# Feed forward in pairs of sequences with a split f32r expansion; local attention with the normalisation ahead of the subtraction

### What is the reference?

```python
x = x + xattn(_layernorm(x), ctx)                 # 16 heads of 8
y = _layernorm(x)
for l in range(2):                                # HID = 341
    h = shift_token(y)                            # the upper 64 features come from the token before
    q, k, v = split(h @ wqkv[l], 3)               # 8 heads of 64
    q, k = rotary_xpos(l2norm(q) * qs, l2norm(k) * ksc)
    y = y + local_attention(q, k, v) @ wo[l]      # softmax over a window
    h = shift_token(y)
    h = (h - mu) / sqrt(var + 1e-5) * lg + lb
    a, g = split(h @ w1[l] + b1[l], 2)            # w1: 128 x 682
    y = y + (a * gelu(g)) @ w2[l] + b2[l]         # w2: 341 x 128
x = x + y
```

### What was edited?

The feed forward takes two sequences a step, in 16 steps a layer. The expansion is done as f32r: w1 is split once a layer into `w1r`, the transposed tokens of a pair (256 columns) each step into `hfr`, and each tile of hidden features takes three products for the gate and three for the value. A tile's two halves share one PSUM bank of four that go round. Copy, shift, gelu, gating, residual and the sum at the end work on 256 columns or two sequences at a time; the copy of the tokens now lies one step ahead of shift and statistics. The stages of the feed forward are five instead of seven steps deep. In the local attention VectorE's subtraction moves behind the normalisation.

```diff
-    F_COPY, F_SHIFT, F_STAT, F_NORM, F_UP, F_DOWN = 0, 1, 2, 3, 5, 6
+    F_COPY, F_STAT, F_NORM, F_UP, F_DOWN = range(5)
-    FB_SHIFT, FB_T, FB_UP, FB_DOWN = 4, 5, ((0, 1), (6, 7)), 3
+    FB_SHIFT, FB_T, FB_DOWN = 4, 5, 3
+    FB_UP = (0, 1, 6, 7)
+    NP = NS // 2
-        F_AT.append(at + NS)
-        at = F_AT[-1] + NS + L_AFTER_F
-    END = F_AT[-1] + NS + F_DOWN
+        F_AT.append(at + NS + F_AFTER_L)
+        at = F_AT[-1] + NP + 1
+    END = F_AT[-1] + NP + F_DOWN
+    PREP_W1 = [PREP_X + 4] + [a + PREP_UP for a in L_AT[1:]]
...
 TensorE, step_f
-                    eng.matmul(ps[:, FB_SHIFT, 0:D // 2], shiftm[:, :], ybf[:, s % RING, D // 2:D], start=True, stop=True)\
+                    eng.matmul(ps[:, FB_SHIFT, 0:D], shiftm[:, :], ybf[:, g % 2, :, D // 2:D], start=True, stop=True)\
                        .then_inc(f_sh.sem, 1)
...
+                def expand(j):
...
                     for half in (1, 0):
-                        for j in range(NJ):
-                            lo = half * HID + 128 * j
-                            mm = eng.matmul(ps[0:rows(j), FB_UP[b][half], j * 128:(j + 1) * 128],
-                                            w1[:, lo:lo + rows(j)], hTf[:, b, :], start=True, stop=True)
+                        cols = slice(half * HID + 128 * j, half * HID + 128 * j + rows(j))
+                        dst = ps[0:rows(j), bank, half * 256:(half + 1) * 256]
+                        eng.matmul(dst, w1r[:, 0, cols], hfr[:, g % 2, 0, :], start=True, stop=False)
+                        eng.matmul(dst, w1r[:, 0, cols], hfr[:, g % 2, 1, :], start=False, stop=False)
+                        mm = eng.matmul(dst, w1r[:, 1, cols], hfr[:, g % 2, 0, :], start=False, stop=True)
...
-                if active(F_SHIFT):
+                if active(F_STAT):
                     shift()
                 if active(F_UP):
-                    expand()
+                    expand(0)
+                    expand(1)
+                if active(F_NORM):
+                    tokens_T()
+                if active(F_UP):
+                    expand(2)
                 if active(F_DOWN):
                     contract()
-                if active(F_NORM):
-                    tokens_T()
...
 ScalarE, step_f: shifted, gates(0), gates(1), tokens_T, gates(2), high_part
+                def high_part():
...
+                    eng.activation(hfr[:, g % 2, 0, :], fhi[:, :].bitcast(fp32), ACT.Copy).then_inc(f_hi.sem, 1)
...
 VectorE, step_l
                 if active(L_SCORE):
                     maxima()
-                    subtract()
                 if active(L_ROT) and t > L_ROT:
                     unit_norm(t - L_ROT)
+                if active(L_SCORE):
+                    subtract()
...
 VectorE, once a layer (ScalarE copies whi to w1r[:, 0, :])
+            def prepare_up(layer, k):
...
+                    eng.tensor_scalar(whi[:, 0:2 * HID], w1[:, :].bitcast(i32), HIGH_BITS, None, ALU.bitwise_and)\
...
+                    eng.tensor_tensor(w1r[:, 1, :], w1[:, :], whi[:, 0:2 * HID].bitcast(fp32), ALU.subtract)\
...
 VectorE, step_f
-                if active(F_STAT):
-                    stats(0)
                 if active(F_NORM):
                     normalise()
                 if active(F_STAT):
-                    stats(1)
+                    stats()
+                    aggregate()
                 if active(F_UP):
                     gated(0)
                 if active(F_STAT):
-                    stats(2)
+                    variance()
                 if active(F_UP):
                     gated(1)
+                if active(F_NORM):
+                    high_part()
+                if active(F_UP):
                     gated(2)
                 if active(F_DOWN):
                     residual()
...
 GpSimd, step_f
+                def low_part():
...
+                    eng.tensor_tensor(hfr[:, g % 2, 1, :], hTf[:, :], fhi[:, :].bitcast(fp32), ALU.subtract)\
...
                 if active(F_COPY):
                     copy_y()
                 if active(F_STAT):
                     inv_std()
-                    if layer == LAYERS - 1:
-                        add_tokens()
+                if active(F_NORM):
+                    low_part()
+                if active(F_STAT) and layer == LAYERS - 1:
+                    add_tokens()
```

More of the change, by code:

```diff
@@ L172, in build @@
         oT = sb("oT", [128, INNER])
-        ybf = sb("ybf", [128, RING, D])
-        gate = sb("gate", [128, 2, NJ, 128])
-        hid = sb("hid", [128, 2, NJ, 128])
+        ybf = sb("ybf", [128, 2, 2, D])
+        gate = sb("gate", [128, NJ, 256])
+        hid = sb("hid", [128, 2, NJ, 256])
+        fst = sb("fst", [128, 2, 6])
+        fmv = sb("fmv", [128, 2, 2, 2])
+        fve = sb("fve", [128, 2, 2])
+        frstd = sb("frstd", [128, 2, 2])
+        fhi = sb("fhi", [128, 256], i32)
+        hfr = sb("hfr", [128, 2, 2, 256], f32r)
+        w1r = sb("w1r", [128, 2, 2 * HID], f32r)
         ps = ctx.enter_context(nc.psum_tensor("ps", [128, 8, 512], fp32))
@@ L230, in ht_bank, with within @@
             return LB_QK if g < 2 else LB_HT
-        def within(t):
-            return lambda lag: 0 <= t - lag < NS
+        def within(t, count=NS):
+            return lambda lag: 0 <= t - lag < count
         block = ctx.enter_context(nc.Block())
@@ L292, in load_ffn @@
             def load_ffn(layer):
[L293 to L297, removed]
+                eng.wait_ge(f_w1.sem, after(f_w1, layer * NP - 1))
+                eng.wait_ge(f_w2.sem, after(f_w2, layer * NP - 1))
+                eng.wait_ge(f_hid.sem, after(f_hid, layer * NP - 1))
+                eng.wait_ge(f_gate.sem, after(f_gate, layer * NP - 1))
+                eng.wait_ge(f_tc.sem, after(f_tc, layer * NP - 1))
+                eng.wait_ge(wf_split, 2 * layer)
                 eng.dma_start(w1[:, :], of(layer, "w1").rearrange("a d n -> d (a n)")).then_inc(wf_in, 16)
@@ L510, in project_qk @@
                         else:
-                            eng.wait_ge(f_shc.sem, after(f_shc, g - 1))
-                            eng.wait_ge(f_tc.sem, after(f_tc, g - 1))
+                            eng.wait_ge(f_shc.sem, after(f_shc, layer * NP - 1))
+                            eng.wait_ge(f_tc.sem, after(f_tc, layer * NP - 1))
                     for c in range(2):
@@ L633, in step_f @@
             def step_f(layer, t):
-                active = within(t)
+                active = within(t, NP)
                 def shift():
-                    s = t - F_SHIFT
-                    g = layer * NS + s
+                    g = layer * NP + t - F_STAT
                     eng.wait_ge(f_yb.sem, after(f_yb, g))
                     eng.wait_ge(f_shc.sem, after(f_shc, g - 1))
-                    if s == 0:
-                        eng.wait_ge(l_raw.sem, after(l_raw, g + NS - 1))
-                        eng.wait_ge(l_sq.sem, after(l_sq, g + NS - 1))
-                    eng.matmul(ps[:, FB_SHIFT, 0:D // 2], shiftm[:, :], ybf[:, s % RING, D // 2:D], start=True, stop=True)\
+                    if t == F_STAT:
+                        eng.wait_ge(l_raw.sem, after(l_raw, (layer + 1) * NS - 1))
+                        eng.wait_ge(l_sq.sem, after(l_sq, (layer + 1) * NS - 1))
+                    eng.matmul(ps[:, FB_SHIFT, 0:D], shiftm[:, :], ybf[:, g % 2, :, D // 2:D], start=True, stop=True)\
@@ L645, in shift @@
                        .then_inc(f_sh.sem, 1)
                 def tokens_T():
-                    s = t - F_NORM
-                    g = layer * NS + s
+                    g = layer * NP + t - F_NORM
                     eng.wait_ge(f_norm.sem, after(f_norm, g))
                     eng.wait_ge(f_tc.sem, after(f_tc, g - 1))
[L652 to L659, removed]
-                        eng.wait_ge(wf_in, (layer + 1) * (16 * N_WF_IN))
[L661 to L665, removed]
-                        for j in range(NJ):
-                            lo = half * HID + 128 * j
-                            mm = eng.matmul(ps[0:rows(j), FB_UP[b][half], j * 128:(j + 1) * 128],
-                                            w1[:, lo:lo + rows(j)], hTf[:, b, :], start=True, stop=True)
-                        mm.then_inc(f_w1.sem, 1)
@@ L672, in contract @@
[L672 to L680, removed]
-                    for j in range(NJ):
-                        k = rows(j) + (j == NJ - 1)
-                        mm = eng.matmul(ps[:, FB_DOWN, 0:128], hid[0:k, b, j, :], w2[0:k, j, :],
-                                        start=(j == 0), stop=(j == NJ - 1))
+                    for i in range(2):
+                        mm = eng.transpose(ps[:, FB_T, i * 128:(i + 1) * 128], xn[:, i, :], ident[:, :])
@@ new lines, in tokens_T @@
+                    mm.then_inc(f_t.sem, 1)
+                def expand(j):
+                    p = t - F_UP
+                    g = layer * NP + p
+                    bank = FB_UP[(g * NJ + j) % 4]
+                    free = g * NJ + j - 4
```

(151 more changed lines are left out.)

48 lines of the change are left out of this document (21 added, 27 removed).

### What did one profiled run look like?

One profiled execution on the slowest core, in us unless ns is written; L12 is line 12 of the kernel. 1 busy time (PEld: TensorE's weight loads), 2 busy tenths in 40 slices (PEclk: granted clock), 3 DMA queues, 4 the chain that ended last, 5 costly groups with the idle time before them and its releaser, 6 DMA issues.

```text
span 1003.2 us, 32033 instructions
## 1 busy us (share of the span) xinstructions
PE 944.4 (94%) x11882; PEld 811.8 (81%) x11944; DVE 842.9 (84%) x1760; ACT 722.9 (72%) x1707; POOL 587.4 (59%) x616
## 2 busy tenths in 40 slices
PE   4999999999789999999999899689999999998998
PEld 3788888898667777777877899578877787787998
DVE  3678878787589999999997777689999999996775
ACT  2666656666468888888886666488888888885664
POOL 2454444544377777777775432577777777773553
PEclk9999999999989999999999999799999999999999
DMA  7200100000000000000000000000000000000011
GB/s 212 58 3 3 36 7 3 4 3 4 1 2 1 2 1 2 2 2 2 2 2 1 12 2 2 21 2 2 2 2 2 2 2 2 2 2 2 23 34 32
DMA packets 17744, 12.55 MB, mean 13 GB/s; under 512 B 4876, under 2 KB 16056, under 8 KB 17592
## 3 DMA queue, kind: packets, MB, share of 16 engines
q1 hardware_dynamic: 17592, 10.50, 3.7%
HBM read 8.40 MB, written 2.10 MB: 10 GB/s over the span
## 4 chain that ended last, share of the span: by engine, by line
PE 41%; DVE 37%; issue 19%; ACT 2%; DVEq 1%; SPq 1%; POOL 0%; DMA 0%; ACTq 0%
PE ps L668 8%; DVE top L1154 7%; DVE t L1110 7%; DVE rot L1144 7%; DVE ss L1120 7%; PE ps L403 6%; PE ps L452 6%; PE ps L349 4%; PE ps L683 4%; PE ps L354 2%; DVE y_all L1189 2%; PE ps L359 2%; DVE hhi L1096 1%; PE ps L644 1%; PE ps L422 1%
## 5 line engine op out<-in xcount | busy, mean ns | idle before, releaser
L1377 POOL TENSOR_TENSOR rn<-ssc,nhalf 128x16 f32<-128x16 f32 x64 | 241.9, 3779 | 11.0 <-DVE ssc L1128 4.5
L1368 POOL TENSOR_TENSOR t<-raw,tab 128x512 f32<-128x512 f32 x128 | 163.1, 1296 | 141.0 <-DVE rot L1144 128.8
L725 ACT ACTIVATE probX<-ps 128x1024 f32<-128x1024 f32 x64 | 67.3, 1051 | 73.3 <-PE ps L359 73.0
L668 PE MATMUL ps<-hTf,w 128*128 128x128 f32 (+1 forms) x768 | 98.6, 278 | 0.0
L1311 POOL TENSOR_TENSOR kT<-kraw,tabx 128x512 f32<-128x512 f32 x32 | 40.6, 1268 | 98.7 <-ACT kraw L734 98.7
L1398 POOL TENSOR_TENSOR rstd<-ve,nhalf 128x1 f32<-128x1 f32 x64 | 36.2, 565 | 102.9 <-DVE ve L1226 102.9
L1246 DVE SCALAR_TENSOR_TENSOR hid<-ps,b,gate 128x128 f32<-128x128 f32 (+1 forms) x192 | 58.6, 342 | 41.0 <-PE ps L668 37.7
L538 PEld LDWEIGHTS ps<-ident,rot 128*128 128x128 f32 x512 | 56.8, 144 | 42.3 <-DVE rot L1144 36.9
L493 PE MATMUL ps<-wr,hr 128*128 128x512 f32 x192 | 88.4, 460 | 2.3 <-ACT sq L824 1.3
L668 PEld LDWEIGHTS ps<-hTf,w 128*128 128x128 f32 (+1 forms) x768 | 88.1, 179 | 0.0
L994 DVE TENSOR_REDUCE top<-ps 128x8 f32<-128x1024 f32 x64 | 78.0, 1218 | 11.6 <-PE ps L349 9.5
(11 more groups left out here) (133 smaller groups left out, 2674.4 us busy)
## 6 DMA issues: line engine op xcount, KB each, us to landing
out_dram<-x_all SPq DMA_DIRECT2D x8, 256.0 KB, 2.3
wqkv<-L_ffn_wqkv_dram SPq DMA_DIRECT2D x2, 768.0 KB, 6.8
w<-L_ffn_w_dram SPq DMA_DIRECT2D x2, 341.0 KB
x_all<-x_dram SPq DMA_DIRECT2D x1, 512.0 KB, 5.6
y_all<-ctx_dram SPq DMA_DIRECT2D x1, 512.0 KB, 6.8
wol<-L_ffn_wo_dram SPq DMA_DIRECT2D x2, 256.0 KB, 5.0
x_all<-x_dram SPq DMA_DIRECT2D x1, 256.0 KB, 3.4
y_all<-ctx_dram SPq DMA_DIRECT2D x1, 256.0 KB, 4.3
```

What stands on the lines that cost most here:

```text
L668: mm = eng.matmul(ps[0:rows(j), FB_UP[b][half], j * 128:(j + 1) * 128], w1[:, lo:lo + rows(j)], hTf[:, b, :], start=True, stop=True)
L1368: eng.tensor_tensor(w[:, :, :, dst], r[:, :, :, src], bc(tab[:, 1:4:2, dst].unsqueeze(2), [128, 2, HL, H2]), ALU.mult)\
L1377: eng.tensor_tensor(rn[:, b, :], ssc[:, b, :], nhalf[:, :], ALU.pow).then_inc(l_rn.sem, 1)
```

### How fast was the old version?

| | before |
|---|---|
| median of 3 runs | 1006.05 us |
| profiled execution: own time / span | 1005.0 / 1003.2 us |
| busy in the span: PE, DVE, ACT, POOL | 944.4, 842.9, 722.9, 587.4 us |
| local attention, 400 to 425 us: PE, DVE, ACT, POOL | 24.72, 24.48, 21.31, 18.34 of 25 us |
| feed forward, 575 to 600 us: PE, DVE, ACT, POOL | 25.00, 18.07, 15.50, 8.70 of 25 us |
| first and last gelu of the feed forward start | 558.7 and 997.9 us |
| one step of local attention (L1110 starts at 399.20 and at 407.77 us) | 8.57 us |

### Did it help?

Change in run time: -3.4%.

The changed kernel takes 972.77 us (median of 4 runs, 969.78 to 973.65) against 1006.24 us (median of 4; the 1006.05 above is the median of three of them); the ratio is 0.9657, 95% interval 0.9609 to 0.9704. It is 33.5 us faster, where 19 were forecast and the range ended at 975 us.

What follows compares the result with a forecast made beforehand. TensorE was taken to bound the feed forward, VectorE the local attention. Sum: 1006 - 18 (feed forward) - 3 (attention) + 1.5 (split of w1), about 987 us, range 975 to 1001.

Steps and rivals of the forecast that it cites:

- the attention, forecast at 3 us: Local attention: normalisation starts 0.61 us sooner, subtraction no longer directly follows its own maximum; perhaps 0.05 us in 64 steps.
- 18 less 1.5 was forecast: Feed forward: 32 pairs gain 0.58 us each, about 18 us; splitting w1 on VectorE costs the second layer some 1.5 us.
- a pair falls from 4.68 to 3.9 us: Feed forward, TensorE: eighteen f32r products cost 2.07 us instead of 2.78, shift slightly cheaper; 0.78 us less a pair.
- the mis-sized term: Feed forward: chain from one contraction's end to the expansion after next, put at 4.0 to 4.2 us a pair, 4.1 taken.
- The split of w1, forecast at 1.5 us: Second layer pays some 1.5 us for it on VectorE; the first layer's split falls where TensorE bounds.
- The way to the other side: Local attention: normalisation's slack behind GpSimd's power almost vanishes; a loop 0.4 us beyond the old step costs 26 us.

### Why was the prediction wrong in size?

**Main cause of the outcome.** The kernel became 33.5 us faster (1006.24 to 972.77 us) for two reasons. The changed feed forward alone, with the old order in the attention, took 985.65 us beside 1005.09 for the kernel before, so it brings 19.4 us. Another 12.9 us (985.65 to 972.77) come from the local attention, where the moved subtraction shortens a step from 8.57 to 8.27 us, by keeping VectorE's clamp (a maximum with a small constant) of the norms out of the time in which GpSimd runs its two multiplications for the rotary. The rest, 1.2 us, is the difference between the two medians of the kernel before.

**The step that failed: the attention, forecast at 3 us.** The prediction gave the new order 0.05 us in each of 64 steps, because the subtraction need no longer follow its own maximum. That term came out: the instruction behind the maxima starts 1.21 us after them instead of 1.25. What the prediction put at nothing, without a reason, was the clamp. It never asked why an instruction on 128x16 numbers stood in the trace with 0.53 us. That clamp ended 0.03 us after GpSimd's rotary, which starts when the normalisation ends. The moved subtraction reads PSUM and lies now beside the rotary, while the clamp comes 0.7 us later relative to it: 0.17 us instead of 0.52. So a step lost 0.35 us at the clamp and 0.04 at the order; in most steps 0.08 us went back, because VectorE's sum of the squares now starts only when ScalarE has made them (404.95 and 404.98 us in the kernel after).

With VectorE's order of before and a rotary shortened by 0.56 us (half of its second product left out) the clamp took 0.17 us, the step 8.22 to 8.27 us and the kernel 988.47 us beside 1005.09. That shows that the overlap is what cost the time. With the new order and a rotary made to start after the subtraction the clamp took 0.52 us again; the kernel then took 986.34 us, but the added wait made a ring through GpSimd as long as the step, so this run shows what stretches the clamp and not what it costs.

The attention was worth 9.9 us more than the 3 forecast, the feed forward with the split of w1 2.9 us more (19.4 where 18 less 1.5 was forecast). From 987 us the first miss alone leads to about 977 us, still inside the range that ended at 975; the two together carry it out.

The Trainium skill, page "SBUF — State Buffer", section "Who interferes with whom", says that a VectorE `tensor_scalar` in a two-port mode and a GpSimd instruction share one pair of ports, that the one issued first keeps it for the whole instruction and that the other fully blocks. By that rule a clamp issued during the rotary ends just behind it; this trace agrees, with 0.03 us between the ends in the kernel before and in the one with the subtraction put back. For GpSimd's power it does not come out so: a `tensor_scalar` of 128x128 took 0.22 us at 408.71 us in the middle of a power (406.48 to 410.29), and here the measurement decides. Which ports are involved, and in which mode the clamp ran, no run here shows.

**The feed forward: mechanism right, one term too cautious, one missing.** That TensorE bounds and that a pair falls from 4.68 to 3.9 us (3.91) came out, the size in part by luck. The f32r products start about 0.12 us apart within a group, as forecast (0.115), but 0.20 us pass behind the first one that follows a transpose or a shift, and the eighteen took 2.30 us (1.51 and 0.79) and not 2.07. Transposes and shift, which were to stay nearly as they were, fell from 0.56 to 0.27 us a pair, and the two errors nearly cancel. The prediction then put the period at 4.1 us, because a chain through residual, normalisation, statistics, gating, the power and GpSimd's low part was estimated at 4.0 to 4.2 us. This is the mis-sized term: the chain takes 3.66 us, from the residual at 584.11 to the end of the low part at 587.77 in the timeline below, and TensorE, running without a gap, needs that part at 587.91. So the pairs gave 0.77 x 32, about 25 us, and not 18.

VectorE, GpSimd and TensorE in the feed forward of the kernel after:

```profile
584.11 0.42 DVE L1325 TENSOR_TENSOR y_all<-ps,y_all 128x256 f32<-128x256 f32 x1 [0.41 <-PE ps L702]
...
587.04 0.73 POOL L1466 TENSOR_TENSOR hfr<-hTf,fhi 128x256 fp32r<-128x256 f32 x1
...
587.91 0.37 PE L686 MATMUL ps<-hfr,w1r 128*128 128x256 f32 x1
588.03 0.42 DVE L1325 TENSOR_TENSOR y_all<-ps,y_all 128x256 f32<-128x256 f32 x1 [0.41 <-PE ps L702]
```

Not in the sum was what changes at the seam. From the last maximum of an attention to its last residual 13.9 us pass instead of 10.1, in both layers, and in the trace the expansions of the first pairs now lie among the last attention steps (the first gelu starts at 550.6 us, before the last residual at 554.5). With the subtraction put back the figure is also 13.9, so it belongs to the feed forward; that the overlap is the reason was not tried. Most of it is work done earlier and not time lost: from the last maximum on, the two feed forwards became 11.4 and 11.1 us shorter, 22.5 of the 25 us that the pairs give. The second attention takes 2.2 us of them back (268.6 instead of 266.4 us with the subtraction put back), 1.2 of these through the split of w1. Where the expansion of the pairs used four-byte products, a pair took 4.38 us and the kernel 989.11 us: of the gain of 0.77 us a pair 0.30 comes from working on two sequences at a time and 0.47 from f32r.

**The split of w1, forecast at 1.5 us.** In the second layer the two steps that hold it last 9.6 and 10.0 us instead of 8.27, together 3.0 us. The clearing of the low bits took 1.50 us there and 0.51 us in the first layer. VectorE and GpSimd of the kernel after:

```profile
671.58 2.51 POOL L1437 TENSOR_TENSOR t<-raw,tab 128x512 f32<-128x512 f32 x2 [1.49 <-DVE rot L1184]
...
672.96 1.50 DVE L1257 TENSOR_SCALAR whi<-w 128x682 int32<-128x682 int32 x1
```

The same in the kernel with the subtraction put back:

```profile
678.18 2.77 POOL L1436 TENSOR_TENSOR t<-raw,tab 128x512 f32<-128x512 f32 x2 [2.13 <-DVE rot L1184]
...
678.97 0.86 DVE L1256 TENSOR_SCALAR whi<-w 128x682 int32<-128x682 int32 x1
```

In the kernel after the rotary ends at 674.09 and the clearing 0.37 us later: it was issued beside the rotary, as the clamp was before. With the subtraction put back it was issued during the first of the two multiplications, ended 0.38 us behind that one, and the second multiplication took 1.54 us instead of 1.27. There the two steps together are only 1.2 us longer than two others. So the new order, which frees the clamp, costs 1.8 us at the split.

**The way to the other side occurred in small.** The prediction feared that the normalisation would now wait for GpSimd's power, which makes the inverse norms out of the clamped ones, and it does. In the kernel after, the power ends at 410.29 us (406.48 + 3.81) and the next normalisation starts at 410.38. The same 0.09 us lies between them in 61 of the 64 steps, whether the step takes 8.18 or 8.27 us; before the change it was mostly 0.74. The loss is small: the normalisation starts 1.21 us after the maxima (1.22 us long), while the instruction behind an addition of 1.23 us starts 1.14 us after it (407.57 and 408.71 us), so the wait is about 0.07 us a step (an estimate from these rows). It did not grow because the power started sooner too, once the clamp in front of it was short. The room is used up, however: saving VectorE work between the clamp and the normalisation would bring nothing in this kernel.

**What stays open.** The time to the first maximum grew by 2.2 us. TensorE pauses for 1.98 us at 126.4 us, in the middle of one product's group, with no releaser. The pause is absent before the change and with only the subtraction put back. It appears with 1.70 to 1.98 us in the three other runs, also in the kernel of before with the shortened rotary, which has no split of w1; so the split is not its cause. In the traces it goes with a late load of 16 KB of instructions: in the four kernels that pause this load starts 8.9 to 9.1 us after the one before it, at 126.0 to 126.7 us, and TensorE goes on 1.2 to 1.5 us after its end; in the other two it starts 6.8 and 6.9 us after the one before, at 124.4 and 124.1. Why it is late was not settled.

### What carries over to other kernels?

Where VectorE bounds, look for a small instruction whose median is a multiple of its least time, here 516 ns against 175, and see whether it ends with one of GpSimd's; then put work that runs at its usual length there beside GpSimd's instruction (here one that reads PSUM), or move either of the two, before anything is made cheaper. When an instruction starts the same 0.09 us after another engine's in every step, it waits for that engine, even where no idle time is listed. In a stage that TensorE bounds, price a cheaper kind of product by the distance between starts, the first of a group apart, and ask for the seams of the pipeline as well, where here about 2 of 25 us did not arrive. A chain that is estimated a few per cent longer than the bound deserves both cases in the range. A run that adds a wait to bring an overlap back should be checked for a ring that the wait closes.

### What did the runs show of the hardware?

- VectorE's clamp of 128x16 takes 0.17 us alone and 0.51 to 0.53 us when it is issued 0.5 us before the end of GpSimd's rotary. The subtraction from PSUM (0.68 us) and the sum of 1024 columns of squares in SBUF (1.21 us) ran their usual time beside the rotary. The hold works both ways: with the clearing of w1 running, the rotary's second multiplication took 1.54 us instead of 1.27. The power of 128x16 on GpSimd (3.81 us, 406.48 to 410.29) did not hold VectorE back: the multiplication at 406.32 and the addition at 407.57 ran their usual 1.22 and 1.23 us beside it.
- TensorE's f32r products start 0.23 us apart at 512 columns and 0.12 us at 256 (0.20 behind the first that follows a transpose or a shift); four-byte products take 0.23 us at 128 columns (two records, 1.39 us for six) and 0.43 us at 256.
